# Four PSUM accumulators for pooling, sums of squares at the end of the routing stage, and two shifted copies on GpSimd

**Profile.** The page is one execution under the profiler, slowest core; times in us unless marked ns, Lnnn a source line. Parts: engine busy times, 40 slices in busy tenths (PEclk is TensorE's granted clock), DMA queues, the critical chain, the costliest instruction groups (busy, mean ns, idle before and its releaser), DMA issues. The chain is left out here.

```text
span 3394.5 us, 60487 instructions
## 1 busy us (share of the span) xinstructions
PE 3046.7 (90%) x25663; PEld 1390.5 (41%) x25663; DVE 2620.3 (77%) x2633; ACT 2433.2 (72%) x2978; POOL 232.5 (7%) x323
## 2 busy tenths in 40 slices
PE   5789999996978999997878999999688999999678
PEld 4543333334834333333744333333473433333355
DVE  4847998996657989988574899899675798989823
ACT  3329999994418999996424999998541899999520
POOL 1000000000000000000000000000000000000000
PEclk9899999996989999998788999999699999999879
DMA  0004565551002555553000555554100356555389
GB/s 29 0 1 110 122 128 116 126 122 63 1 0 63 116 127 122 127 117 102 14 0 12 114 126 122 119 128 104 63 1 0 75 116 127 121 121 127 87 294 365
DMA packets 66032, 325.12 MB, mean 96 GB/s; under 512 B 15488, under 2 KB 15904, under 8 KB 34512
## 3 DMA queue, kind: packets, MB, share of 16 engines
q0 software_dynamic: 36608, 251.67, 33.4%
q1 hardware_dynamic: 27984, 60.97, 5.3%
q10 hardware_dynamic: 1152, 8.39, 0.6%
HBM read 64.69 MB, written 21.43 MB: 25 GB/s over the span
## 5 line engine op out<-in xcount | busy, mean ns | idle before, releaser
L1255 DVE TENSOR_TENSOR S<-S,ring 128x2048 f32<-128x2048 f32 x736 | 1686.8, 2292 | 200.7 <-ACT ring L1234 153.5
L1234 ACT ACTIVATE ring<-ps 128x1536 f32<-128x1536 f32 x1024 | 1483.6, 1449 | 0.0
L1167 PE MATMUL ps<-ring,V 128*32 128x512 f32 x8192 | 1083.6, 605 | 11.3 <-DVE inverse_over_qlo L1263 11.3
L1232 ACT ACTIVATE ring<-ps 128x512 f32<-128x512 f32 x1024 | 613.7, 599 | 63.8 <-PE ps L1156 61.5
L1156 PEld LDWEIGHTS ps<-qhi,khi 32*128 32x128 f32 x4096 | 196.7, 182 | 873.8 <-ACT ring L1232 821.8
L1156 PE MATMUL ps<-qhi,khi 32*128 32x512 f32 x4096 | 520.3, 497 | 20.4 <-ACT ring L1232 12.6
L1156 PE MATMUL ps<-qlo,khi 32*128 32x512 f32 x4096 | 415.9, 393 | 0.0
L1156 PE MATMUL ps<-qhi,klo 32*128 32x512 f32 x4096 | 414.2, 393 | 0.0
L1167 PEld LDWEIGHTS ps<-ring,V 128*32 128x32 f32 x8192 | 165.7, 108 | 398.9 <-issue 361.5
L1141 POOL DMA_DIRECT2D M<-ring x192 | 161.4, 841 | 1447.5 <-ACT ring L1234 762.6
L832 PE MATMUL ps<-C,XT 128*128 128x512 f32 x512 | 220.8, 593 | 5.8 <-DVE C L748 5.8
(11 more groups left out here) (254 smaller groups left out, 2473.9 us busy)
## 6 DMA issues: line engine op xcount, KB each, us to landing
M<-ring POOLq DMA_DIRECT2D x224, 1024.0 KB, 7.3
W<-in_L_ffn_weight_dram POOLq DMA_DIRECT2D x16, 1024.0 KB, 10.4
W<-in_L_ffn_weight_dram SPq DMA_DIRECT2D x16, 1024.0 KB, 15.6
X<-in_x_dram SPq DMA_DIRECT2D x20, 512.0 KB, 5.3
t_scratch<-X SPq DMA_DIRECT2D x4, 2048.0 KB, 8.5
inverse_over_qlo<-zi_scratch SPq DMA_DIRECT2D x112, 64.0 KB, 4.6
tin<-t_scratch SPq DMA_DIRECT2D x3, 2048.0 KB, 12.4
out_dram<-tin ACTq DMA_DIRECT2D x6, 1024.0 KB, 7.0
```

Of the source, the lines that this page charges most:

```text
L1167: last = nc.tensor.matmul(ps[h * D:(h + 1) * D, 7, :], V[:, kt, h * D:(h + 1) * D], PR[:, t % PBUFS, h * BANK:(h + 1) * BANK], start=(kt = ...
L1232: nc.scalar.activation(PR[:, t % PBUFS, 0:BANK], ps[:, 0, :], ACT.Exp, scale=SCALE1).then_inc(sem("exp_done"), 1)
L1234: nc.scalar.activation(PR[:, t % PBUFS, BANK:H * BANK], ps[:, s:s + 3, :].rearrange("p a n -> p (a n)"), ACT.Exp, scale=SCALE1).then_inc(s ...
L1255: nc.vector.tensor_tensor(dst, dst, PR[:, t % PBUFS, :], ALU.add).then_inc(sem("tile_added"), 1)
```

**Starting point.**

| | us |
|---|---|
| median of 3 runs | 3405.64 (3403.35 to 3407.68) |
| the profiled execution | 3396.33 |
| its span | 3394.5 |
| TensorE busy | 3046.7 (90%) |
| TensorE weight loads busy | 1390.5 (41%) |
| VectorE busy | 2620.3 (77%) |
| ScalarE busy | 2433.2 (72%) |
| GpSimd busy | 232.5 (7%) |
| mean granted TensorE clock | 0.939 |

**Reference program.**

```python
x = x + contextual_attention(group_norm(x), mask)     # patches of the half-size image matched with each other
t = tokens(x)                                         # (4, 4096, 128)
t = t + self_attention(layer_norm(t))                 # 4 heads over 4096 tokens
t = t + experts(layer_norm(t))

# in contextual_attention, Xd = X[:, :, ::2, ::2] (32x32 pixels)
norms  = sqrt(sum(conv_W * conv_W, axis=(2, 3, 4)))   # conv_W: the 3x3 patches of Xd
scores = einsum('bpcuv,blcuv->blp', Xp, conv_W / maximum(norms, EPS))

# in experts, E = 64 experts, K = 8 tokens each
probs  = softmax(x @ gate_w.T + gate_b, axis=1)       # over the tokens
topv, topi = top_k(probs, 8)                          # 8 tokens of each expert
pooled = einsum('bked,bke->bed', x[topi], topv)       # what each expert gets
```

**Patch.** Pooling matmul `j` goes into bank `j % 4`, and VectorE adds the four with a reduction as it copies the pool out; the transposes of the selection move to banks 4 to 7. The sums of squares leave the contextual stage and stand at the end of TensorE's part of the routing stage (and of the set-up stage), in banks 5 to 7; the contextual stage's VectorE reads them there at its start without a wait. ScalarE makes four of the six shifted copies, GpSimd the other two, of `low_lo`. Two small uses of PSUM move to other places.

```diff
--- before.py
+++ after.py
@@ -52,6 +52,7 @@
 LOGIT_BOUND = 64.0
 EG = 4
 NEG = E // EG
+POOLS = 4
 WBUFS = 4
 LANES = P // EG
 LOADS = 4
@@ -110,7 +111,7 @@
                   "mask_ready", "mask_turned", "mask_kept", "moved_on", "parity_ready", "pasted", "rows_folded", "scores_ready", "scores_scaled",
                   "shifted_ready", "source_kept", "source_turned", "turned_out", "unfolded_used", "added",
                   "bias_in", "canvas_added", "channel_stats", "first_done", "gelu_done",
-                  "group_stats", "heads_normed", "lanes_ready", "logits_ready", "norms_ready", "norms_rooted",
+                  "group_stats", "low_shifted", "heads_normed", "lanes_ready", "logits_ready", "norms_ready", "norms_rooted",
                   "out_stored", "outputs_ready", "outputs_turned", "margins", "parts_ready", "projected", "projection_added",
                   "result_kept", "result_out", "result_turned", "root_ready",
                   "second_done", "spread", "squares_read", "squares_ready", "squares_summed", "sums_inverted", "sums_out", "sums_stored", "sums_packed", "inverse_stored", "inverse_in",
@@ -336,15 +337,15 @@
             chain(nc.vector.tensor_copy(ge2[:, 0:1], gmv[:, 0:1]))
             nc.vector.scalar_tensor_tensor(ge2[:, 1:2], gmv[:, 0:1], gmv[:, 0:1], gmv[:, 1:2], ALU.mult, ALU.add).then_inc(sem("channel_stats"), 1)
 
-        def group_statistics(pe):
+        def group_statistics(pe, bank):
             pe.wait_ge(sem("channel_stats"), 1)
-            nc.tensor.matmul(ps[:, 7, 0:2], gmat[:], first.ge2[:], start=True, stop=True).then_inc(sem("group_stats"), 1)
-
-        def group_variance(dve, chain):
+            nc.tensor.matmul(ps[:, bank, 0:2], gmat[:], first.ge2[:], start=True, stop=True).then_inc(sem("group_stats"), 1)
+
+        def group_variance(dve, chain, bank):
 
             dve.wait_ge(sem("group_stats"), 1)
             m, v, t = first.gmv[:, 0:1], first.gmv[:, 1:2], first.gsm[:, 1:2]
-            chain(nc.vector.tensor_copy(first.gmv[:], ps[:, 7, 0:2]))
+            chain(nc.vector.tensor_copy(first.gmv[:], ps[:, bank, 0:2]))
             chain(nc.vector.tensor_tensor(t, m, m, ALU.mult))
             chain(nc.vector.tensor_tensor(v, v, t, ALU.subtract))
             nc.vector.tensor_scalar(v, v, GN_EPS, None, ALU.add).then_inc(sem("variance_ready"), 1)
@@ -369,16 +370,37 @@
             nc.vector.tensor_tensor(first.low_lo[:, inside, inside], down, first.low_hi[:, inside, inside].bitcast(f32),
                                     ALU.subtract).then_inc(sem("parts_ready"), 1)
 
-        def shift_columns(act):
-
-            for k, part in enumerate((first.low_hi, first.low_lo)):
-                act.wait_ge(sem("parts_ready"), k + 1)
-                for v in range(3):
-                    cols = part[:, :, v:v + LOW].bitcast(f32)
-                    nc.scalar.activation(first.shifted[k][v][:, 0:LT], cols[:, 0:LOW].rearrange("p (q t) c -> p t q c", t=LT), ACT.Copy)
-                    for r in (LT, LT + 1):
-                        ins = nc.scalar.activation(first.shifted[k][v][:, r], cols[:, r:r + LT * (ROWS - 1) + 1:LT], ACT.Copy)
-                    ins.then_inc(sem("shifted_ready"), 1)
+        def shift_most(act):
+
+            for k, v in ((0, 0), (0, 1), (0, 2), (1, 0)):
+                if v == 0:
+                    act.wait_ge(sem("parts_ready"), k + 1)
+                cols, into = (first.low_hi, first.low_lo)[k][:, :, v:v + LOW].bitcast(f32), first.shifted[k][v]
+                nc.scalar.activation(into[:, 0:LT], cols[:, 0:LOW].rearrange("p (q t) c -> p t q c", t=LT), ACT.Copy)
+                for r in (LT, LT + 1):
+                    ins = nc.scalar.activation(into[:, r], cols[:, r:r + LT * (ROWS - 1) + 1:LT], ACT.Copy)
+                ins.then_inc(sem("shifted_ready"), 1)
+
+        def shift_rest(pool):
+
+            pool.wait_ge(sem("parts_ready"), 2)
+            for v in (1, 2):
+                cols, into = first.low_lo[:, :, v:v + LOW].bitcast(f32), first.shifted[1][v]
+                nc.gpsimd.tensor_copy(into[:, 0:LT], cols[:, 0:LOW].rearrange("p (q t) c -> p t q c", t=LT))
+                for r in (LT, LT + 1):
+                    ins = nc.gpsimd.tensor_copy(into[:, r], cols[:, r:r + LT * (ROWS - 1) + 1:LT])
+                ins.then_inc(sem("low_shifted"), 1)
+
+        def sum_squares(pe):
+
+            pe.wait_ge(sem("squares_ready"), 1)
+            pe.wait_ge(sem("margins"), 1)
+            flat = first.sq[:].rearrange("p r c -> p (r c)")
+            for k in range(3):
+                n = min(BANK, PAD * PAD - k * BANK)
+                last = nc.tensor.matmul(ps[:, 5 + k, 0:n], ones[:], flat[:, k * BANK:k * BANK + n], start=True, stop=True)
+            last.then_inc(sem("squares_summed"), 1)
+
 
         with ExitStack() as tmp:
             tmp.enter_context(nc.sbuf_tensor("kept_parts", [P, first_bytes // 4], f32))
@@ -423,6 +445,7 @@
                         chain(nc.gpsimd.memset(left[q * LOW:q * LOW + 1, :], 0.0))
                     nc.gpsimd.memset(mpad[:], 0.0).then_inc(sem("consts"), 1)
                     clear_margins(pool)
+                    shift_rest(pool)
 
                 @block.tensor
                 def _(pe):
@@ -436,7 +459,8 @@
                     for n in range(2):
                         nc.tensor.matmul(ps[:, 1 + n, :], ones[0:1, :], picked[:, 16 * n:16 * n + 16, :],
                                          start=True, stop=True).then_inc(sem("tr"), 1)
-                    group_statistics(pe)
+                    group_statistics(pe, 7)
+                    sum_squares(pe)
                     pe.wait_ge(sem("mask_ready"), 1)
                     for lt in range(LT):
                         last = nc.tensor.matmul(ps[:, 4, lt:lt + 1], mm[0:1, lt * P:(lt + 1) * P], ones[0:1, 0:1], start=True, stop=True)
@@ -445,7 +469,7 @@
                 @block.scalar
                 def _(act):
                     group_root(act)
-                    shift_columns(act)
+                    shift_most(act)
 
                 @block.vector
                 def _(dve):
@@ -460,7 +484,7 @@
                     channel_statistics(dve, chain)
                     dve.wait_ge(sem("tr"), 4)
                     nc.vector.tensor_tensor(bp[:], ps[:, 3, 0:1], bp[:], ALU.add).then_inc(sem("ready_a"), 1)
-                    group_variance(dve, chain)
+                    group_variance(dve, chain, 7)
                     normalize_channels(dve, chain)
                     dve.wait_ge(sem("consts"), 2)
                     nc.vector.tensor_copy(wgT[:], ps[:, 0, 0:E]).then_inc(sem("ready_a"), 1)
@@ -522,20 +546,22 @@
                             nc.tensor.matmul(ps[0:E, g, :], wgT[:], xnT[:, g * BANK:(g + 1) * BANK],
                                              start=True, stop=True).then_inc(sem("logits_ready"), 1)
                         pe.wait_ge(sem("logits_out"), NC)
-                        group_statistics(pe)
+                        group_statistics(pe, 0)
 
                         for j in range(NT):
                             if j % 8 == 0:
                                 pe.wait_ge(sem("scaled"), j // 8 + 1)
-                            last = nc.tensor.transpose(ps[:, j // 8, (j % 8) * E:(j % 8 + 1) * E], rest[:, j * P:(j + 1) * P], ident[0:E, 0:E])
+                            last = nc.tensor.transpose(ps[:, 4 + j // 8, (j % 8) * E:(j % 8 + 1) * E], rest[:, j * P:(j + 1) * P], ident[0:E, 0:E])
                             if j % 8 == 7:
                                 last.then_inc(sem("turned_sel"), 1)
 
                         for j in range(NT):
                             if j % 8 == 0:
                                 pe.wait_ge(sem("kept_sel"), j // 8 + 1)
-                            last = nc.tensor.matmul(ps[:, 4, 0:E], tok[:, j, :], selT[:, j, :], start=(j == 0), stop=(j == NT - 1))
+                            last = nc.tensor.matmul(ps[:, j % POOLS, 0:E], tok[:, j, :], selT[:, j, :],
+                                                    start=(j < POOLS), stop=(j >= NT - POOLS))
                         last.then_inc(sem("pooled_done"), 1)
+                        sum_squares(pe)
 
                     @block.scalar
                     def _(act):
@@ -554,12 +580,13 @@
                         group_root(act)
                         for k in range(4):
                             act.wait_ge(sem("turned_sel"), k + 1)
-                            nc.scalar.activation(selT[:, 8 * k:8 * k + 8, :], ps[:, k, :].rearrange("p (r n) -> p r n", n=E), ACT.Copy).then_inc(sem("kept_sel"), 1)
-                        shift_columns(act)
+                            nc.scalar.activation(selT[:, 8 * k:8 * k + 8, :], ps[:, 4 + k, :].rearrange("p (r n) -> p r n", n=E), ACT.Copy).then_inc(sem("kept_sel"), 1)
+                        shift_most(act)
 
                     @block.gpsimd
                     def _(pool):
                         clear_margins(pool)
+                        shift_rest(pool)
 
```

(16 more changed lines are left out.)

**Predicted.** The prediction took TensorE to end the routing stage last, with pooling bound by its weight loads. It summed 3405.6 + 13 (routing) - 11 (contextual) to about 3408 us and predicted 3407 us, range 3380 to 3417.

**Effect.** The edit hardly moved the run time (+0.41%).

| | before | after |
|---|---|---|
| median, 22 runs each, us | 3403.22 (3392.23 to 3411.52) | 3416.66 (3402.16 to 3423.48) |
| ratio to before | | 1.0041, 95% interval 1.0032 to 1.0050 |
| span of the profiled execution, us | 3394.5 | 3414.8 |
| mean granted TensorE clock | 0.939 | 0.930 |

The change makes the kernel 0.41% slower. The two profiled executions lie 20.3 us apart, more than the medians (13.4 us); the span of a single execution moves by some us, so single spans are read here by stage. The execution of the kernel before that was profiled is also one of its quicker ones (3396.33 us against its median of 3403.22), while the changed kernel's is an ordinary one (3416.54 against 3416.66). So some 7 of the 20.3 us lie between executions and are not the change's.

What follows compares the result with a forecast made beforehand.

Steps and rivals of the forecast that it cites:

- pooling would not get faster: Routing stage: pooling, 217 ns per instruction at the half clock, looks bound by its weight loads; no gain from four accumulators.
- the strongest way to the other side: Routing stage: pooling waits on its own accumulator, might fall to about 8 us; time about 3385 us; faster given 0.36.
- ScalarE's shorter part would free nothing: Routing stage: taking two of ScalarE's six copies away, about 2.7 us, frees nothing by itself, as TensorE ends last.
- the sums would lengthen the routing stage by 3.3 us each: Routing stage's end: sums of squares, 3.65 us, stand behind pooling; about +3.3 us, four times, +13 us.
- The first image's sums: Set-up stage: these sums of squares go beside VectorE's mask work, for nothing.
- the contextual stage would give back 11 us: Contextual stage's start: without the sums up to 3.65 us saved, 1.8 if score matmuls inherit half; four times -7 to -14, taken -11.

**Why the prediction was wrong.**

**That pooling would not get faster: right.** The prediction held that pooling does not wait for its accumulator: its weight loads fill nearly all of its time, and the value projection, which accumulates nothing, would be as slow per instruction at half its clock. With four accumulators pooling took 13.92 us against 13.91, at a granted clock of 0.50 both times. That rules out the strongest way to the other side, the forecast of 3385 us. (Its pooling time of about 8 us was also a little short: 64 instructions at the 139 ns of the selection transposes are 8.9 us.) It does not show that the load alone binds. The Trainium skill, "TensorE: Matmul & The Clock Gate", section "LDWEIGHTS (loading the stationary operand)", gives a load as about P/1.2 ns with P the columns. By that, a load of 128 columns is 107 ns, an estimate; the trace has 217 ns from one pooling instruction to the next, so it disagrees if the load alone is the limit, and the measurement decides. At the full clock, in the value projection, the same kind of load comes every 114 ns.

**That ScalarE's shorter part would free nothing: right.** TensorE ended last in the routing stage; ScalarE's copies were done 4.7 us ahead of the end of pooling. GpSimd's copy of 128x1024 took 1.05 us, as ScalarE's does. With the sums put back, and four accumulators and GpSimd's copies kept, the kernel took 1.0003 times the time before (0.9993 to 1.0013).

**That the sums would lengthen the routing stage by 3.3 us each: right, a little low.** From the first pooling matmul to the first memset of the next stage it is 3.6 us more three times and 3.2 us once (ahead of the experts), 14.0 us in all, where 13 was forecast. This is the main cause of the measured outcome: the sums stand behind the engine that ended last. With the sums alone moved the ratio was 1.0045 (1.0032 to 1.0057); with them taken out of the loop altogether these 14 us were gone (67.4 us from pooling to the next stage against 81.2, sums over four images). The first image's sums, which the forecast put into the set-up stage for nothing, did cost nothing that shows: the stage took 0.8 us more, and 1.6 us more in a kernel with the sums put back.

**That the contextual stage would give back 11 us: wrong, and this decided it.** The forecast took a range of 7 to 14 us and went on with 11, so the sum came to +2 us; +13.4 us was measured. Two things are in it. First, the sums ran at the low clock at the start of their stage (0.50 between 846 and 850 us of the trace before). Without them the first 18 score matmuls stood there, and took 6.97 us instead of 5.77 in the second image. The heads of the four contextual stages were 8.7 us shorter; over the whole stages 6.5 us were left, below the lower end of the range. Second, nothing of that reached the end. In the trace self-attention, which was not touched, took 533.3 us instead of 529.4 in two images more. There the granted clock stood near 0.50 for its first 13.7 us, and ScalarE, which sets the pace at the head of that stage, was fed too slowly: 10.98 us of work in 14.00 instead of 13.99. Over seven kernels' traces, 14 images with such a start took 523.5 to 524.0 us from the first score matmul of self-attention on, and 8 images without it 519.7 to 520.0. That the saving is lost is shown by the times, not by one trace alone. A kernel with no sums in the loop at all was not faster than the one before (1.0011, interval 1.0003 to 1.0020). A kernel with the sums in both places was not slower than the changed one (1.0036, interval 1.0023 to 1.0049, against 1.0041, interval 1.0032 to 1.0050). So 4.2 us of TensorE work at the start of the contextual stage, four times, costs nothing that can be measured; the forecast priced it at 7 us at the least.

**What stays open.** Self-attention's slow start was seen in 5 of 12 images where the sums stand at the start of the contextual stage (three kernels), and in 11 of 12 where they don't (three kernels). That is one execution of each kernel, and its four images are not independent. But the mean granted clocks of the timed executions point the same way: 0.935 to 0.940 with the sums at the start of the contextual stage alone, 0.929 to 0.933 with no sums in the loop (other stages have a share in these means). The kernel with both sets of sums had one slow start in four, which speaks against the sums at the end of the routing stage as its cause. How a shift of a few microseconds earlier in the loop decides whether the clock falls there was not isolated. Four matmuls set ahead of self-attention made the dip later and shorter (6.8 or 10.2 us), but took 3.60 us each time and won nothing (ratio 1.0046, interval 1.0033 to 1.0060). The experts took 3.7 us more in the trace of the changed kernel, but also 4.2 us more in that of the kernel with the sums put back, which is as fast as before; that difference is not the change's.

**What to carry to other kernels.**

Work moved from the head of one stage to the tail of the stage ahead is free only if its engine is not the one that ends last there: look at the last end of every engine before the barrier first. Work at the head of a stage that starts at a low TensorE clock is cheaper than its duration, as whatever follows it would run slowly in its place; count what the next matmuls lose. And a saving ahead of a long stage is to be followed into that stage: here its first microseconds depended on the granted clock, and in the timed runs nothing of the saving was left.

**What the runs showed of the hardware.**

The size of the clock's effect on an untouched stage was not expected: 13.7 us at the half clock at the start of self-attention cost 3.9 us of 520, and 6.8 us cost 1.5 to 2.8. ScalarE sets the pace at the head of that stage, and behind it TensorE is busy 99.59 and ScalarE 97.95 of 100 us. Nor was it expected that TensorE could go through pooling without a gap, 13.92 us, and through 4.17 us of sums behind it with the granted clock at 0.50 throughout. In the second image the clock then stood at 1.00 between 848 and 851 us, while TensorE did nothing, and was back at 0.50 for the first score matmuls (853 to 857 us).

The Trainium skill, "TensorE: Matmul & The Clock Gate", section "HAM oscillation — how this bites in real kernels", describes a kernel whose TensorE cools in every wait and begins every tile at the low clock. The trace agrees: behind TensorE's wait of 5.40 us at the stage's start the first 18 score matmuls took 6.97 us, mostly at 0.50, and the next 18, at 1.00 (860 to 864 us), took 4.72.
